# Writing out the order of all engines for the stages behind attention

### What is the reference?

```python
def attention(x):                                   # 16 heads of 64
    q, k, v = split_heads(x @ W_w.T + W_b)
    return merge(softmax(q @ k.T * DH ** -0.5) @ v) @ out_w.T + out_b

def gated(x):
    f = sigmoid(x @ wf.T + c0 @ uf.T + bf)
    i = sigmoid(x @ wi.T + c0 @ ui.T + bi)
    g = tanh(x @ wc.T + c0 @ uc.T + bc)
    c = f * c0 + i * g
    return tanh(x @ wo.T + c @ uo.T + bo)

x = x + layernorm(attention(layernorm(x)))
x = x + layernorm(gated(layernorm(x)))
```

### What was edited?

```diff
--- before.py
+++ after.py
@@ -58,29 +58,29 @@
         return {15: [("out", p, 0)], 22: [("out", p, 1)], 24: [("zT", 0)], 26: [("const",)], 27: [("zT", 1)],
                 30: [("out", p, 2)]}.get(r, [])
 
-    stages = (("out", 9), ("attn", 8), ("attn_moments", 12), ("attn_rstd", 15), ("x1_shifted", 11),
-              ("z_moments", 12), ("z_rstd", 15), ("z_norm", 11), ("zT", 9), ("z_copy", 6),
-              ("gate_i", 8), ("gate_g", 8), ("gate_f", 8), ("h_z", 1), ("mix", 13), ("c", 8), ("x1", 1), ("h", 9),
-              ("h_moments", 12), ("h_rstd", 15), ("h_norm", 14), ("y", 8))
-
 
     in_rounds = {21: (("attn_moments", 0),), 22: (("x1_shifted", 0), ("z_moments", 0)), 23: (("z_norm", 0),),
                  24: (("attn_moments", 1),), 25: (("x1_shifted", 1), ("z_moments", 1)), 26: (("z_norm", 1),),
                  30: (("attn_moments", 2),), 31: (("x1_shifted", 2), ("z_moments", 2))}
 
+
+
+    after = (
+        (("gate_i", 0), ("gate_g", 17), ("gate_f", 34), ("mix", 30), ("h_b", 61), ("h_z", 72), ("c", 82), ("h", 95),
+         ("h_moments", 123), ("h_rstd", 136), ("h_norm", 165), ("y", 186)),
+        (("gate_i", 9), ("gate_g", 25), ("gate_f", 43), ("mix", 45), ("c", 116), ("h_b", 132), ("h_z", 143), ("h", 155),
+         ("h_moments", 193), ("h_rstd", 206), ("h_norm", 215), ("y", 226)),
+        (("z_norm", -5), ("zT", 51), ("z_copy", 62), ("x1", 65), ("gate_i", 106), ("gate_g", 115), ("gate_f", 124),
+         ("mix", 133), ("c", 158), ("h_b", 165), ("h_z", 172), ("h", 189), ("h_moments", 230), ("h_rstd", 241),
+         ("h_norm", 255), ("y", 265)),
+        (("out", 84), ("attn", 95), ("attn_moments", 102), ("attn_rstd", 115), ("x1_shifted", 134), ("z_moments", 145),
+         ("z_rstd", 158), ("z_norm", 175), ("zT", 178), ("z_copy", 190), ("h_b", 200), ("gate_i", 205), ("gate_g", 213),
+         ("gate_f", 222), ("mix", 224), ("h_z", 231), ("x1", 239), ("c", 245), ("h", 250), ("h_moments", 275),
+         ("h_rstd", 288), ("h_norm", 303), ("y", 314)))
+
     def tail(self):
-        begins = (("gate_i", 0), ("gate_i", 10), ("z_norm", -5), ("out", 75))
-        names = [stage for stage, _ in self.stages]
-        items = [(-1, 0, "normalise"), (0, 1, "normalise")]
-        for c, (begin, at) in enumerate(begins):
-            for stage, lasts in self.stages[names.index(begin):]:
-                if stage == "x1" and c < 2:
-                    continue
-                if stage == "h_moments" and c < 3:
-
-                    at = max(at, (104, 142, 168)[c])
-                items.append((at, c, stage))
-                at += lasts
+        items = [(-1, 0, "normalise"), (-1, 1, "normalise")]
+        items += [(at, c, stage) for c, stages in enumerate(self.after) for stage, at in stages]
         return [(stage, c) for _, c, stage in sorted(items)]
 
 
@@ -182,7 +182,17 @@
         def bank(c, second):
             return ps[:, (0, 4, 6, 2)[c] + second, :]
 
-        OUT, ZT, GATE, HID = 0, 1, (0, 0, 1), 1
+        OUT, ZT = 0, 1
+
+        def gate_bank(stage, c):
+
+            if stage == "gate_f" and c == 3:
+                return bank(1, 0)
+            return bank(c, 1 if stage == "gate_g" else 0)
+
+        def hidden_bank(c):
+
+            return bank(c, 1) if c < 3 else bank(0, 0)
 
         x_in = [sem(f"x{c}_in") for c in range(4)]
         x_again_in, ident_in_sem, vec_in = sem("x_again_in"), sem("ident_in"), sem("vec_in")
@@ -457,12 +467,12 @@
                     j = ("gate_f", "gate_i", "gate_g").index(stage)
                     act.wait_ge(aux_free, full(("const",)))
                     act.wait_ge(gate_full, gate_number(stage, c) + 1)
-                    nc.scalar.activation((forget, take, fresh)[j][:, cols], bank(c, GATE[j]),
+                    nc.scalar.activation((forget, take, fresh)[j][:, cols], gate_bank(stage, c),
                                          ACT.Tanh if stage == "gate_g" else ACT.Sigmoid,
                                          bias=gate_bias[:, j:j + 1]).then_inc(gates_ready, 1)
                 elif stage == "h":
                     act.wait_ge(h_full, c + 1)
-                    nc.scalar.activation(h_sb[:, cols], bank(c, HID), ACT.Tanh).then_inc(h_ready, 1)
+                    nc.scalar.activation(h_sb[:, cols], hidden_bank(c), ACT.Tanh).then_inc(h_ready, 1)
 
 
         @block.vector
@@ -891,13 +901,10 @@
                     for g in (2 * q, 2 * q + 1):
                         pv_whole(g)
 
-            def gate(c, j):
-                nc.tensor.matmul(bank(c, GATE[j]), weight(j), xnT[:, c * CH:(c + 1) * CH],
-                                 start=True, stop=True).then_inc(gate_full, 1)
-
             pe.wait_ge(probs_ready, STEPS)
             pe.wait_ge(aux_free, 2 * len(plan.units))
             for stage, c in tail:
+                cols = slice(c * CH, (c + 1) * CH)
                 if stage == "out":
                     pe.wait_ge(heads_ready, 2 * BLOCKS)
                     project_out(bank(c, OUT), c).then_inc(out_full, 1)
@@ -908,20 +915,25 @@
                     if stage == "gate_i" and c >= 2:
                         pe.wait_ge(zT_ready, c - 1)
                     if stage == "gate_f":
-                        pe.wait_ge(gates_ready, gate_number("gate_i", c) + 1)
-                    gate(c, ("gate_f", "gate_i", "gate_g").index(stage))
+
+                        pe.wait_ge(gates_ready, gate_number(*(("gate_i", c) if c < 3 else ("gate_f", 1))) + 1)
+                    nc.tensor.matmul(gate_bank(stage, c), weight(("gate_f", "gate_i", "gate_g").index(stage)),
+                                     xnT[:, cols], start=True, stop=True).then_inc(gate_full, 1)
+                elif stage == "h_b":
+                    pe.wait_ge(gates_ready, gate_number(*(("gate_g", c) if c < 3 else ("gate_f", 0))) + 1)
+                    nc.tensor.matmul(hidden_bank(c), ones_row, bo_row, start=True, stop=False)
                 elif stage == "h_z":
-                    pe.wait_ge(gates_ready, gate_number("gate_g", c) + 1)
-                    nc.tensor.matmul(bank(c, HID), ones_row, bo_row, start=True, stop=False)
+                    if c >= 2:
+                        pe.wait_ge(zT_ready, c - 1)
                     for j in range(4):
                         t = 4 * c + j
-                        nc.tensor.matmul(bank(c, HID)[:, j * P:(j + 1) * P], xnT[:, t * P:(t + 1) * P], weight(3),
+                        nc.tensor.matmul(hidden_bank(c)[:, j * P:(j + 1) * P], xnT[:, t * P:(t + 1) * P], weight(3),
                                          start=False, stop=False)
                 elif stage == "h":
                     pe.wait_ge(c_ready, c + 1)
                     for j in range(4):
                         t = 4 * c + j
-                        ins = nc.tensor.matmul(bank(c, HID)[:, j * P:(j + 1) * P], new_c[:, t * P:(t + 1) * P],
+                        ins = nc.tensor.matmul(hidden_bank(c)[:, j * P:(j + 1) * P], new_c[:, t * P:(t + 1) * P],
                                                weight(7), start=False, stop=j == 3)
                     ins.then_inc(h_full, 1)
 
```

### What did one profiled run look like?

The page is one execution under the profiler, slowest core; times in us unless marked ns, Lnnn a source line. Parts: engine busy times, 40 slices in busy tenths (PEclk is TensorE's granted clock), DMA queues, the critical chain, the costliest instruction groups (busy, mean ns, idle before and its releaser), DMA issues.

```text
span 1523.1 us, 31098 instructions
## 1 busy us (share of the span) xinstructions
PE 1470.2 (97%) x12673; PEld 1257.8 (83%) x12673; DVE 1387.4 (91%) x1483; ACT 1145.6 (75%) x1161; POOL 189.8 (12%) x139
## 2 busy tenths in 40 slices
PE   5799999999999999999999999999999999999985
PEld 3498898898889898898889898888878889898753
DVE  7799999999999999999999999999999999999765
ACT  1487887877888788878878778887788787887861
POOL 3100020000200011000200002000110002000333
PEclk9799999999999999999999999999999999999997
DMA  1002222022222211222220222221112222221110
GB/s 40 7 1 9 9 15 8 4 8 9 15 9 10 8 12 5 9 11 8 16 8 4 8 9 15 9 11 6 13 6 8 10 9 9 14 52 7 7 7 28
DMA packets 19549, 17.25 MB, mean 11 GB/s; under 512 B 10128, under 2 KB 15760, under 8 KB 19408
## 3 DMA queue, kind: packets, MB, share of 16 engines
q1 hardware_dynamic: 19408, 15.28, 19.2%
HBM read 5.71 MB, written 1.05 MB: 4 GB/s over the span
## 4 chain that ended last, share of the span: by engine, by line
PE 90%; DVE 4%; issue 2%; ACT 2%; DMA 0%; POOL 0%; SPq 0%; POOLq 0%; DVEq 0%; ACTq 0%
PE ps L708 44%; PE ps L681 30%; PE ps L750 7%; PE ps L829 6%; DVE chunk_max L516 2%; ACT probs L397 1%; PE ps L895 1%; DVE chunk_max L626 1%; PE ps L780 1%; ACT probs_hi L404 1%; DVE stats L472 0%; PE ps L787 0%; PE ps L668 0%; DVE probs_lo L537 0%; PE ps L918 0%
## 5 line engine op out<-in xcount | busy, mean ns | idle before, releaser
L537 DVE TENSOR_TENSOR probs_lo<-probs,probs_hi 128x1024 fp32r<-128x1024 f32 x512 | 647.0, 1264 | 75.6 <-ACT probs_hi L404 64.2
L397 ACT ACTIVATE probs<-ps 128x1024 f32<-128x1024 f32 x512 | 526.1, 1028 | 245.6 <-PE ps L681 241.2
L516 DVE TENSOR_REDUCE chunk_max<-ps 128x2 f32<-128x1024 f32 x496 | 603.3, 1217 | 2.9 <-PE ps L750 2.8
L404 ACT CAST probs_hi<-probs 128x1024 fp32r<-128x1024 f32 x512 | 537.7, 1050 | 19.5 <-PE ps L708 3.4
L681 PE MATMUL ps<-staged 64*128 64x512 f32 x3072 | 478.0, 404 | 4.8 <-ACT probs L397 4.8
L708 PE MATMUL ps<-probs_hi,values_hi 64*128 64x512 f32 x2040 | 451.9, 404 | 0.4 <-ACT numer L447 0.4
L708 PE MATMUL ps<-probs_lo,values_hi 64*128 64x512 f32 x2040 | 437.9, 389 | 0.0
L708 PE MATMUL ps<-probs_hi,values_lo 64*65 64x512 f32 x2040 | 437.9, 390 | 0.0
L681 PEld LDWEIGHTS ps<-staged 64*128 64x128 f32 x3072 | 319.2, 186 | 53.9 <-ACT probs L397 17.7
L708 PEld LDWEIGHTS ps<-probs_lo,values_hi 64*128 64x128 f32 x2040 | 227.7, 184 | 60.8 <-issue 0.2
L708 PEld LDWEIGHTS ps<-probs_hi,values_hi 64*128 64x128 f32 x2040 | 226.9, 185 | 24.8 <-issue 5.8
(11 more groups left out here) (86 smaller groups left out, 479.7 us busy)
## 6 DMA issues: line engine op xcount, KB each, us to landing
recip<-recip SPq DMA_DIRECT2D x31, 256.0 KB, 11.2
wp<-in_w_pair_dram SPq DMA_DIRECT2D x8, 257.0 KB, 2.7
x_first<-in_x_dram SPq DMA_DIRECT2D x4, 256.0 KB, 4.4
max_rows<-minus_max SPq DMA_DIRECT2D x64, 2.0 KB
out_dram<-xn SPq DMA_DIRECT2D x4, 256.0 KB, 2.3
ffn<-in_w_ffn_dram SPq DMA_DIRECT2D x1, 832.0 KB, 12.9
wo<-in_w_out_dram SPq DMA_DIRECT2D x8, 64.0 KB, 1.9
sums<-numer SPq DMA_DIRECT2D x31, 4.0 KB, 2.0
```

Source lines behind the costliest of these rows:

```text
L397: nc.scalar.activation(probs[:, g % 2, :].rearrange("p (b c) -> p b c", c=CH), ps[:, SC:SC + 2, :], ACT.Exp, scale=SCALE).then_inc(probs_r ...
L404: nc.scalar.copy(probs_hi[:, g % 4, :], probs[:, g % 2, :]).then_inc(hi_ready, 1)
L516: nc.vector.tensor_reduce(chunk_max[:, k % 2, :, t, c], ps[:, a:a + 2, :], AX.X, ALU.max).then_inc(aux_free, 2)
L537: nc.vector.tensor_tensor(probs_lo[:, g % 4, :], probs[:, g % 2, :], probs_hi[:, g % 4, :].bitcast(F32), ALU.subtract).then_inc(lo_ready, 1)
```

### What were the times without the change?

| what | value |
|---|---|
| time, median of 3 | 1528.19 us (1528.01 to 1529.13) |
| the profiled execution's own time | 1525.72 us |
| its span in the trace | 1523.1 us |
| PE busy | 1470.2 us, 97% |
| DVE busy | 1387.4 us, 91% |
| ACT busy | 1145.6 us, 75% |
| POOL busy | 189.8 us, 12% |
| 1463.0 to 1478.0 us of the span: PE busy, granted clock | 10.38 of 15.0 us, 0.95 |
| 1478.0 to 1490.0 us: PE busy, granted clock | 12.00 of 12.0 us, 0.92 |
| 1490.0 to 1507.5 us: PE busy, granted clock | 6.97 of 17.5 us, 0.79 |
| 1507.5 to 1515.0 us: PE busy, granted clock | 7.45 of 7.5 us, 0.80 |
| 1515.0 to 1523.1 us: PE busy, granted clock | 0.12 of 8.1 us, 0.65 |

### What was predicted before the run?

The chain of chunk 3, not an engine's total, was taken to set the end; -9.7 (earlier projection) + 0.8 (restart) - 0.5 (to second normalisation) + 1.9 (given back) = -7.5 us, so 1520.7 us, range 1518.0 to 1523.5.

### Did it help?

The kernel needs nearly the same time, 0.44% less.

The changed kernel takes 1521.27 us (median of 7, 1519.76 to 1523.83) against 1528.19 us (median of 7, 1526.15 to 1532.99): ratio 0.9956, 95% interval 0.9947 to 0.9965, so 6.9 us faster. On a second chip it was 1522.09 against 1527.50 us, ratio 0.9962 (0.9950 to 0.9974). The profiled execution took 1520.60 us, its span is 1518.6 us.

What follows compares the result with a forecast made beforehand.

Steps and rivals of the forecast that it cites:

- chunk 3 no longer queues on PE: On PE, chunk 3's projection, waiting behind products of chunks 0 to 2, gets out 9.7 us earlier; nothing is removed.
- sum of -7.5 us: Whole kernel: -9.7 + 0.8 - 0.5 + 1.9 = -7.5 us along the chain of chunk 3.
- the heads stay ready at 1485 us: Chunk 3's heads, ahead of its projection: ready at 1485.1 us, the time taken for the new order too.
- The middle of the chain: From the projection's addition near 1487.0 to the second normalisation near 1495.2 us; gain goes from 8.9 to 9.4 us.
- The slow restart of PE: PE runs dry at about 1480 us waiting for the heads, then restarts slowly; about 0.9 us charged for the projection.
- The gain given back at the end: Behind tanh, chunk 2's steps on POOL and DVE hold h_moments3 until near 1508.3 instead of 1515.79 us; +1.9 us.
- The strongest way to the other side: PE at half clock for roughly 18 us of work behind the wait; kernel about 1533.6 us; slower given 0.02.

### Why was the prediction right, and where its sum was off?

**The main cause: chunk 3 no longer queues on PE.** Forecast was that the end hangs on the chain of the last chunk, chunk 3, whose projection stood on PE behind the products of chunks 0 to 2 for 9.7 us after its heads (the last result of attention) were ready. That holds. In the changed kernel the projection starts 7.8 us earlier and the tail, from the first gate product of chunk 0 to the end, is 4.4 us shorter between the two first traces (4.2 to 6.3 us over all five traces of the two kernels); the medians say 6.9 us and, on a second chip, 5.4 us. Putting the projection alone back behind the hidden product of chunk 0 and the gates of chunk 2 delayed it by 6.9 us and cost 9.9 us (1532.00 against 1522.09), all that was won and more; chunk 1 was held back there too, as DVE's order has chunk 3's addition ahead of a step of chunk 1. With the projection and the first three steps behind it moved ahead and all else as before, the kernel became 2.2 us faster (1525.30 against 1527.45): the place on PE is needed, but chunk 3's shifted sum then stood on DVE behind chunk 0's moments until 25.8 us into the tail, where the changed kernel starts it at 22.1. So the order of the other chunks' stages has to let the chain through as well; which of its other moves bring what wasn't separated. The new PSUM banks of chunk 3 had no run of their own either: the steps that they bear on, from its second normalisation to its tanh, became 0.5 us shorter, and that holds what the clock gave as well.

**The forecast time** of 1520.7 us in a range of 1518.0 to 1523.5 held: 1521.27 us. But the sum of -7.5 us behind it was too large by the traces, and two of its steps missed. That the time held all the same is in part luck: the -4.4 us of the first traces, taken from 1528.19 us, give 1523.8 us, just outside the range.

**The step that failed: that the heads stay ready at 1485 us.** The prediction took the time at which the heads are ready from the kernel before and moved only PE. But the new opening sends the gate g of chunks 0 and 1 through ACT early, so POOL forms the products of chunks 0 and 1 while DVE does the normalisation of chunk 2 that stands ahead of the inversion of the last sums. That normalisation took 3.02 us instead of 1.12, and the heads came 1.9 us later. Holding POOL's products of chunks 0 and 1 back until it had ended (and that of chunk 2 until chunk 3's shifted sum had ended, later than the heads) brought it to 1.12 us, the heads 1.9 us forward and the tail from 47.8 to 45.8 us (1519.66 against 1522.09 us). So 1.9 us is a cost of the change, shown, not argued. The Trainium skill, page "SBUF — State Buffer", section "Who interferes with whom", has this as a rule: a `tensor_scalar` from SBUF to SBUF can take the pair of ports that DVE and GpSimd share, and whoever issues first holds it for the whole instruction while the other waits. The rows agree: two of the four DVE instructions took 1291 and 1300 ns, one beside each of two POOL products of 1264 and 1272 ns, and the other two 334 and 335 ns.

**The middle of the chain was 1.2 us too short.** From the addition of the projection's result to the second normalisation the prediction had 8.2 us, the trace 9.4 us. In it POOL's addition of the epsilon took 0.64 us twice instead of 0.23, each time with DVE's `c` of another chunk beside it, and the shifted sum took 2.20 us instead of 1.14 beside POOL's product of chunk 2. A second trace of the changed kernel had that sum at 1.14 us and took 9.6 us all the same: POOL's product came later, a power behind it took 1.41 us instead of 1.04, and chunk 0's normalisation, ahead of chunk 3's on DVE, waited 0.9 us for it. So the stall on DVE was traded for one on POOL. The term that was too small is what the other chunks' steps on POOL and DVE take from chunk 3 in between; how it divides among them stays open. With 1.9 and 1.2 us taken off, the forecast of -7.5 us becomes the -4.4 us of the two first traces.

**The slow restart of PE was sized right.** It was charged with 0.9 us for the projection; the projection took 2.08 us after 5.4 us of waiting, where it took 1.06 before, so 1.0 us. PE's granted clock was 0.64 from 1478 to 1490 us, and 0.50 (1.2 GHz, the lower of its two levels) while the projection ran. With filler products on PE up to the projection it took 1.05 us and the hidden product of chunk 0 1.06 instead of 1.92; they ended too late, so the kernel gained nothing from it. The Trainium skill, page "TensorE: Matmul & The Clock Gate", section "Loop structure matters more than you think", describes long waits of PE between its products, there for a DMA, as what drops it to half rate. The rows agree, here for a wait for DVE, with 2.08 against 1.05 us for the same eight records.

**The gain given back at the end was foreseen.** The prediction had the last moments of chunk 3 wait about 2.4 us behind chunk 2's normalisation, since POOL does the shift of chunk 3 ahead of the power of chunk 2. The trace has 2.2 us between the end of chunk 3's tanh and these moments. Swapping the two on POOL let chunk 2's normalisation start 1.0 to 1.2 us earlier and brought 0.2 to 0.4 us at the end: the shift then ran beside that normalisation, which took 1.85 us instead of 1.12.

**Why the medians still came near the forecast.** The kernel before was traced three times: its tail took 52.0, 53.9 and 52.1 us. In the long one ten records of gate products behind a wait of PE took 6.82 us instead of 5.42 and the last six 5.01 instead of 4.30, at the lower clock for longer. The changed kernel's tail took 47.6 and 47.8 us. A part of the measured gain is thus that the kernel before loses more to the clock in some of its executions. All ten traces are in line with it. With the old opening, PE waits and then has those ten records ahead of chunk 3's projection: they took 5.45, 5.42, 6.82 and, with the projection moved ahead, 6.43 us. With the new opening the twelve records of the gates took 5.31 us in all six traces, and the slow stretch came only behind them, where PE has to wait for the heads anyway: the bias row took 1.12 us in two traces and 2.07 in four. How often each kernel loses time wasn't counted beyond these, and the steps ahead of the tail spread by more than 3 us besides; the rest of the difference between traces and medians isn't settled.

**The strongest way to the other side**, PE at half clock for all of the tail and 1533.6 us, didn't occur; the run with the projection put back shows how it starts. There PE waited 4.4 us ahead of the last transposes, and the products behind it took 1.92, 2.07 and 4.46 us instead of 1.06, 1.12 and 2.84: 3.7 of the 9.1 us that its tail lost came behind that wait.

### What carries over to other kernels?

When a tail of several engines ends on one chunk's chain, look in the chain of waits for the first step whose operand is long ready, and move that step ahead of the others' work; then walk the chain through the order of every engine, since one stage of another chunk ahead of it on any engine gives the gain back. A reordering also changes which instructions lie side by side: count elementwise products on POOL beside DVE's normalisations as a wait of their full length, and place them where DVE reads PSUM, as beside the reciprocal here. Where PE runs dry for as long as here (4.4 to 5.4 us), price its first products behind the gap at twice their time, and compare such tails over several traces.

### What did the runs show of the hardware?

- A `tensor_scalar` on DVE (128x128, SBUF to SBUF) beside a product of two SBUF tensors on POOL doesn't slow down in part but waits for its end: 1291 and 1300 ns beside two products of 1264 and 1272 ns, 334 and 335 ns behind them. DVE's reciprocal from PSUM kept its 3.36 us beside the same products.
- POOL waits as well: its shift of x1 takes 1.45 us with DVE's `c` beside it and 1.04 us alone, its addition of the epsilon 0.64 instead of 0.23 us.
- The same products on PE behind the same wait of 4.6 us took 5.42 us in one execution of the unaltered kernel (granted clock 0.82) and 6.82 us in another (0.64).
